# Scores behind the latent unit moved to the end of their step, and the copy of its turned probabilities moved to VectorE

### What is the reference?

```python
xn = layernorm(x)                                # x: 1 x 4096 x 256
Q, K, V = xn @ wq, xn @ wk, xn @ wv              # 16 heads of 16
local = softmax(mask(Q K^T / 4)) V               # windows of 64, with the 64 before them
GQ = xn @ wgq                                    # 8 latent heads of 16
GK, GV = pool64(xn @ wgk), pool64(xn @ wgv)      # 64 latents
rem = softmax(causal(GQ GK^T / 4)) GV @ r_out_w
attn = (sigmoid(Q.gl) * local + sigmoid(Q.gr) * rem) @ w_out
ffn = sum over expert 0 and the best of 1..7: gate * ((silu(xn W1^T) * (xn W3^T)) W2^T)
out = x + attn + ffn
```

### What does the change do?

The scores of steps with k % 5 = 3 go behind the transposes, the small products and the projection piece of their step, ahead of the value products. The copy of the latent unit's transposes out of bank 4 moves from ScalarE to VectorE, in the step k % 5 = 0, behind VectorE's read of that step's scores. VectorE's drains of projection pieces move from the end of their step to the next step, behind its read of scores.

```diff
@@ TensorE
-                    def step(it, k):
+                    def scores(k):
                         s_ = k // NU
...
+                    def step(it, k):
+                        s_ = k // NU
+
+                        if k % UN != FIRST[1]:
+                            scores(k)
+
                         n = k - LT
                         if 0 <= n < NT * UN:
                             pe.wait_ge(m["p_sc"], n + 1)
                             if n:
-                                pe.wait_ge(m["pt_a"], n)
+                                turned_copy(pe, n - 1)
...
+                        if k % UN == FIRST[1]:
+                            scores(k)
+
                         n = k - LP
                         if 0 <= n < NT * UN and n % UN not in FIRST:
...
-                            pe.wait_ge(m["pt_a"], n + 1)
+                            turned_copy(pe, n)
@@ VectorE
+                        ps, p, part = piece(k - 1)
+                        if p is not None and p not in PA and part == KD - 1:
+                            take_piece(it, ps, p, bank[5])
+
+                        n = k - LT
+                        if 0 <= n < NT * UN and unit(n)[1] < 0:
+                            if n > 3:
+                                v.wait_ge(m["pv"], n - 3)
+                            v.wait_ge(m["pt_ps"], n + 1)
+                            nc_ = GH * seen(unit(n)[0])
+                            V.tensor_copy(pt1[n % 4][:, 0:nc_], bank[4][:, 0:nc_]).then_inc(m["pt_d"], 1)
+
                         if k % NU == 0 and 0 < s_ < NS:
                             gates(None, s_)
...
-                        ps, p, part = piece(k)
-                        if p is not None and p not in PA and part == KD - 1:
-                            take_piece(it, ps, p, bank[5])
@@ ScalarE
-                        if 0 <= n < NT * UN:
+                        if 0 <= n < NT * UN and unit(n)[1] >= 0:
```

More of the change, by code:

```diff
@@ L104, in moe_block @@
             pooled zero_out rt_exp rt_oh rt_pre rt_done gk_ps gk_done gmats wqt_ps wqt_sb wg_ps wg_sb x_hi x_lo half
-            proj_ps proj_a proj_d prev_k gate_e s_ps s_rd p_exp f_mul f_rdy p_sc rt_rd pt_ps pt_a pv
+            proj_ps proj_a proj_d prev_k gate_e s_ps s_rd p_exp f_mul f_rdy p_sc rt_rd pt_ps pt_a pt_d pv
             xr_a rem_ps cmb2 yt_ps yt_a mt_d o_ps o_d mx_done xt_out e_xh e_xl e_u e_silu e_h e_hh e_hl e_y
@@ L220, in unit, with plain, turned_copy @@
                 return k // UN, (0, 1, -1, 2, 3)[k % UN]
+            def plain(k):
+                return k - (k + UN - 3) // UN
+            def turned_copy(eng, n):
+                if unit(n)[1] < 0:
+                    eng.wait_ge(m["pt_d"], unit(n)[0] + 1)
+                else:
+                    eng.wait_ge(m["pt_a"], plain(n) + 1)
             def tail(k, r):
@@ L607, in step @@
                             if k % NU == 0:
-                                pe.wait_ge(m["proj_a"], at(it, 2 * len(PA), len(PA) * s_ + (pa_before(FV) if k else len(PA))))
-                                pe.wait_ge(m["proj_d"], at(it, 2 * (NPC - len(PA)), (NPC - len(PA)) * (s_ + 1)))
+                                pe.wait_ge(m["proj_a"], len(PA) * s_ + (pa_before(FV) if k else len(PA)))
+                                pe.wait_ge(m["proj_d"], (NPC - len(PA)) * (s_ + 1))
                                 if s_:
```

### Where does the old version spend its time?

How to read it: one execution, slowest core, us unless ns; L and a number is a source line. 1 busy time by engine, 2 the same in 40 slices (tenths; PEclk the granted TensorE clock), 3 DMA queues, 4 the chain that set the end, 5 groups by cost and what they waited for, 6 DMA issues and landing times. The chain is left out here.

```text
span 1121.2 us, 27795 instructions
## 1 busy us (share of the span) xinstructions
PE 1031.6 (92%) x9640; PEld 856.2 (76%) x9641; DVE 594.5 (53%) x2167; ACT 538.3 (48%) x1735; POOL 458.8 (41%) x409
## 2 busy tenths in 40 slices
PE   5977898988989888689999999999998999999998
PEld 5855666666666665478888888888887888888887
DVE  7667767667676768623333333333332444544444
ACT  2245988989888888622222222222222223332332
POOL 8532987455444547743427071643601111001110
PEclk9988999999999999989999999999998999999999
DMA  8291433101010012143031313404001110111110
GB/s 282 75 329 48 129 120 97 24 9 31 9 24 17 16 23 96 37 150 141 28 140 44 125 41 127 140 28 140 28 15 43 57 58 26 40 47 56 56 38 19
DMA packets 53613, 82.77 MB, mean 74 GB/s; under 512 B 6032, under 2 KB 43024, under 8 KB 53264
## 3 DMA queue, kind: packets, MB, share of 16 engines
q1 hardware_dynamic: 39696, 43.80, 12.5%
q0 software_dynamic: 9600, 33.56, 8.5%
q10 hardware_dynamic: 4224, 4.19, 1.1%
HBM read 48.51 MB, written 26.74 MB: 67 GB/s over the span
## 5 line engine op out<-in xcount | busy, mean ns | idle before, releaser
L1207 PE MATMUL bank<-weights,fxh 128*128 x608 | 168.2, 399 | 1.3 <-DVE fxl L1259 1.2
L1363 PE MATMUL bank<-exh,weights 128*128 128x512 f32 x512 | 160.2, 394 | 2.8 <-PEq L1095 2.8
L1345 POOL DMA_INDIRECT gat<-yg_rows,slot x32 | 30.3, 948 | 245.6 <-DVE acc L1425 204.3
L1207 PEld LDWEIGHTS bank<-weights,fxh 128*128 128x128 f32 x608 | 112.5, 190 | 23.3 <-issue 1.8
L933 DVE CUSTOM_DVE_ANT_0 wraw<-bank,mask 128x128 f32<-128x128 f32 x512 | 117.6, 286 | 21.1 <-PE bank L630 20.5
L1264 DVE TENSOR_TENSOR hs<-sl,bank 128x512 f32<-128x512 f32 x76 | 52.3, 688 | 137.1 <-ACT sl L1131 137.0
L432 POOL TENSOR_TENSOR wraw<-wraw,fs 128x512 f32<-128x512 f32 (+1 forms) x80 | 80.0, 1000 | 92.7 <-DVE fs L955 74.8
L1131 ACT ACTIVATE sl<-bank 128x512 f32<-128x512 f32 x76 | 45.5, 599 | 146.9 <-PE bank L1207 146.9
L1226 PE MATMUL bank<-weights,hth 128*128 x608 | 113.6, 288 | 2.2 <-DVE htl L1271 2.2
L1363 PEld LDWEIGHTS bank<-exh,weights 128*128 128x128 f32 x512 | 97.0, 191 | 23.1 <-issue 3.0
L432 POOL TENSOR_TENSOR prob<-prob,fs 128x512 f32<-128x512 f32 (+1 forms) x80 | 80.0, 1001 | 75.7 <-DVE fs L955 61.5
(11 more groups left out here) (235 smaller groups left out, 2335.7 us busy)
## 6 DMA issues: line engine op xcount, KB each, us to landing
st<-in_w_t POOLq DMA_DIRECT2D x21, 1024.0 KB, 7.7
vs<-v SPq DMA_DIRECT2D x64, 96.0 KB, 2.2
xg_rows<-zrow SPq DMA_DIRECT2D x1, 4864.0 KB, 17.2
xin<-xg_rows SPq DMA_DIRECT2D x38, 128.0 KB, 2.0
yg_rows<-ysb SPq DMA_DIRECT2D x38, 128.0 KB, 1.7
acc<-in_x SPq DMA_DIRECT2D x8, 512.0 KB, 5.2
xn_rows<-xn_t ACTq DMA_DIRECT2D x8, 512.0 KB, 3.3
xn_cols<-xnt SPq DMA_DIRECT2D x1, 4096.0 KB, 11.9
```

Source lines behind the costliest of these rows:

```text
L1207: last_ = T.matmul(bank[2 * q + ab][:], st_[:, k, :], wt[:, bass.ds(par, 1), k, ab, 512 * q:512 * q + 512].rearrange("p o f -> p (o f)"), ...
L1363: last_ = T.matmul(bank[2 * (c % 2) + ab][:], wt[:, B0, k, ab, P * c:P * c + P], xs[:, k, :], start=(n == 0), stop=(n == 3 * KD - 1))
```

### How fast was the old version?

| | |
|---|---|
| Median of 3 runs | 1120.43 us |
| Profiled execution | 1122.89 us, its span 1121.2 us |
| TensorE (PE) matmul busy | 1031.6 us, 92% |
| VectorE (DVE) busy | 594.5 us, 53% |
| ScalarE (ACT) busy | 538.3 us, 48% |
| GpSimd (POOL) busy | 458.8 us, 41% |
| 360 to 400 us alone | PE 35.73, DVE 28.12, ACT 34.98, POOL 19.53 us |

### What did the forecast say?

It took the attention stage around the latent unit as one chain through VectorE, with TensorE the busiest engine. Of at most 14 x 1.27 = 18 us lost it kept about 11, predicting 1131 us, range 1111 to 1145.

### Did it help?

New time over old: 1.0367, so slower.

The kernel became slower: 1159.86 us (median of 4 runs, 1158.98 to 1162.82) against 1120.3 us, a ratio of 1.0367 with a 95% interval of 1.0336 to 1.0398. That is 39.6 us. The direction was forecast, the size was not: 1131 us was predicted, and 1145 us was the upper end.

What follows compares the result with a forecast made beforehand.

Steps and rivals of the forecast that it cites:

- The wait is part of a chain through VectorE: Attention stage, around the latent unit: fillers of TensorE's 15.0 us wait delay the scores, VectorE's reads and all behind them.
- A projection piece in the step of the moved scores: Attention stage, 14 tiles of seven supers: scores start 1.27 us later in each, at most 18 us lost.
- The other tiles have a piece ahead of the scores already or none at all, so little wait is removed and little lost: Attention tiles without a piece in the moved scores' step: little wait removed and little lost, no us given.
- I keep about 11 us: Whole kernel: the net loss kept from at most 18 us, after offsets on the other side.
- the later drains: VectorE, attention stage: draining pieces behind its next score read offsets some of the loss; no separate size given.
- the slack of the first 16 tiles: Attention stage: a half-wide latent unit leaves these tiles more slack, offsetting some loss; no separate size given.
- VectorE's copy, some 0.7 us: VectorE, attention stage: it gains the copy, some 0.7 us estimated from its 128x512 subtraction; ScalarE loses 0.59 us a tile.
- The other side: Attention stage: VectorE's slack takes late scores, TensorE wins most of 15.0 us, about 1110 us; chance of faster 0.28.

### Why the prediction had the direction right and the size wrong

The main cause is the place of the score products. With the scores put back at the head of their step, and the copy and drains left on VectorE as changed, the kernel took 1119.78 us (0.9997 of the kernel before). With the scores moved and nothing else it took 1168.95 us (1.0452).

**The wait is part of a chain through VectorE: held.** The prediction said that TensorE's wait for VectorE's subtraction of the latent unit cannot simply be filled, because what fills it stands ahead of the next score products and VectorE waits for these. After the change that wait is 0.9 us in place of 18.4. The mix (VectorE's gated remote product) is transposed by TensorE in the following step, and these transposes wait 33.8 us in place of 5.0. The next tile's first scores start on average 6.01 us behind the subtraction's end, 4.86 us before the change.

**A projection piece in the step of the moved scores costs 1.27 us a tile in 14 tiles, 18 us at most: held, in about this size.** From the first scores of a tile to those of the next, these 14 tiles took 20.0 us longer in the profile after, 1.43 us a tile; between two kernels of equal time such a sum differed by 3.9 us. With the scores behind the transposes and the remote product but ahead of the piece the excess of these tiles was 5.4 us, and the kernel took 1140.59 us, 19.3 us less than the changed one.

**"The other tiles have a piece ahead of the scores already or none at all, so little wait is removed and little lost": failed.** This is the step that made the sum too small. The 14 tiles with a piece in the step before lost 19.7 us and the last four 2.7 us, as much as the tiles that the sum counted. Little wait was removed, as the prediction said: in those 14 tiles TensorE had waited for the subtraction four times, 2.8 us in all. But there, too, the scores now stand behind the transposes and the remote product, and start on average 1.26 us behind the subtraction's end in place of 0.24. In the run with the scores ahead of the piece the order of these tiles was that of the changed kernel: they kept 16.7 of their 17.1 us of mix waits and still lost 12.3 us. What they lost beyond that beside slower neighbours, 7.4 us, is not explained.

The prediction followed the late scores only to the next scores, and not to what else VectorE does behind the late read. The mix, whose input is ready long before, is next but one in VectorE's order, and TensorE needs it in the following step. The Trainium skill, page "PSUM — Partial Sum Buffer", section "Engine vs sequencer instructions", says that VectorE's queue is a strict first-in, first-out one and that matmuls run in program order. The trace agrees: the remote product started at 381.91 us and took 0.60 us, the mix began at 386.08 us behind the late read, and TensorE's transposes and all behind them stood for 1.42 us. With the mix moved ahead of the read its waits fell from 33.8 to 1.4 us and the time to 1144.46 us. That won 15 us and not 34, because the next first scores then waited 28.7 us for VectorE's reads (6.4 us before that edit).

**"I keep about 11 us", 18 us less what the later drains and the slack of the first 16 tiles give back: failed.** The half-wide latent units of the first 16 tiles did not help: the eight counted tiles among these lost 12.5 us, the six later ones 7.6 us. The later drains did not outweigh the loss: copy and drains together are worth about 9 us beside late scores (1168.95 us with the scores moved alone, 1159.86 us with all three), and this is already in the 39.6 us. Two costs stood in no term. The transposes wait 15.3 us for ScalarE's copies out of bank 4 (2.8 us before), since no score product covers the copy now (0.5 us with the scores put back). And TensorE ran for stretches behind such waits at half its clock; its busy time in the stage rose by 10.1 us, from 333.43 to 343.49 us.

**VectorE's copy, some 0.7 us: the size held, and it costs nothing.** The copies take 0.69 us, and 0.42 us in the first 16 tiles, where the unit is half as wide. TensorE's transposes wait 8.0 us for them; with the scores at the head of their step the same copies and 8.1 us of the same waits left the time where it was.

**The other side, that VectorE has the slack to take late scores, about 1110 us: did not come.** VectorE has slack (it was busy for 28.12 of 40 us in a stretch of the stage before), but it is spread over the tile and does not lie where the scores are read: VectorE's idle time for scores ahead of these reads rose from 20.3 to 72.0 us in the stage.

### What carries over to other kernels?

A wait at which two engines hand a single buffer back and forth is filled only with work that delays neither engine: what is put ahead of the producer is paid by the consumer, and by everything that stands behind the read in the consumer's order. Before such a move, list what the consumer does next and who needs it, and put work whose input is early, as the mix here, ahead of the wait. A cost worked out for the tiles that a filler visits is no bound for the tiles that it does not: here the tiles in which TensorE had hardly waited lost 19.7 us. What is put ahead of a product is worth at most the wait that it fills, and the rest of it is delay.

### What did the runs show of the hardware that was not expected?

TensorE's clock fell in the middle of a stage in which it was busy for most of the time. It was granted 1.00 while it stood for 1.42 us and was busy for 3.68 of 5.50 us, and then 0.67 and 0.50 in the next 2.5 and 1.6 us, in which it was busy throughout; the fall came between 388.2 and 388.4 us. Such waits did not bring it down everywhere: from 200 to 300 us it stayed at 1.00 with seven waits of the mix transposes, 6.3 us in all. One output projection of a tile, four matmuls, took 1.13 us in the kernel before at full clock; in another tile of the kernel after, in a stretch at 0.50, it took 2.08 us:

```profile
415.74 2.08 PE L680 MATMUL bank<-ow,mixt 128*128 128x256 f32 x4
```

The Trainium skill, page "TensorE: Matmul & The Clock Gate", section "What's actually happening", names two levels, 1.2 and 2.4 GHz, and says that the gate goes by how busy the engine has been. The trace agrees with both levels (0.50 and 1.00), and with the order of events: the clock fell behind the stretch with the waits.
